# A width-3 convolution of a transformer block: four output tokens from six products instead of two from four

### What is the reference?

```python
# x: (2, 4096, 4096) f32, normalised over the last axis before the block
x = lax.conv_general_dilated(inputs, conv_w, window_strides=(1,), padding='SAME',
                             dimension_numbers=('NWC', 'WIO', 'NWC')) + conv_b   # conv_w: (3, 4096, 3072)
q, k, v = jnp.split(x, 3, axis=-1)          # each 1024 wide
# per-head projections of q, k, v; causal attention in blocks of 128 tokens;
# output projection wo, then proj_w (1024 -> 4096); LayerNorm; residual
...
# then: up_w (4096 -> 8192), relu squared, down_w (8192 -> 4096); fc1/expert/fc2 branch
# scaled by routing weights; LayerNorm; sum; LayerNorm; residual
```

### Which lines change?

Four tokens come from six products (evaluation points 0, infinity, +-0.5, +-1.5) in place of two from four. A phase now has six groups of 16 matmuls of 256 columns. Two of the groups use the taps g0 and g2 as they are; the other four need g0 + a²g2 ± a·g1 for a = 0.5 and 1.5. ScalarE makes the four scaled taps of a phase (`scaled_taps`), VectorE six sums and differences (`forms_a`, `forms_b`), and `conv_out` has eight VectorE operations for a chunk in place of four, after four ScalarE copies in place of two. Eight raw tap slots take the place of six, and six derived ones are added. Conversions between the tap loads come after every 18th load rather than every 6th; more of them are issued later, and six granules of `down_w` are not converted ahead any more.

```diff
 CO_SMALL = 3072
 F_JUNK = 768
...
-R_FORMS = (3840, 36608, 118528, 151296)
+R_FORMS = (3840, 118528)
...
-N_CONVSL = 6
...
+N_CONVSL = 8
...
+N_CDER = 6
...
-TP = 62
+TQ = 31
 NTILE = 9
+NQ = 256
+NF = 6
+PT_A = 0.5
+PT_B = 1.5
...
-CVT_PRE = tuple((f, gr) for f in range(FB) for gr in range(NGR) if f in (0, 7) or gr % 5 in (0, 1, 3) or gr % 10 == 2)
+CVT_PRE = tuple((f, gr) for f in range(FB) for gr in range(NGR) if f in (0, 7) or gr % 5 in (0, 1, 3) or gr == 2)
...
+    a2, b2 = PT_A * PT_A, PT_B * PT_B
+
+    def paired(point, other2, scale):
+
+        return [0.0] + [scale * v for v in (-point * other2, -other2, point, 1.0)] + [0.0]
+
+    rows = np.array([
+        [a2 * b2, 0.0, -(a2 + b2), 0.0, 1.0, 0.0],
+        [0.0, a2 * b2, 0.0, -(a2 + b2), 0.0, 1.0],
+        paired(PT_A, b2, -0.5),
+        paired(-PT_A, b2, -0.5),
+        paired(PT_B, a2, 0.25),
+        paired(-PT_B, a2, 0.25),
+    ], np.float32)
+    t = np.zeros((128, NF, TQ), np.float32)
+    for j in range(TQ):
+        t[4 * j : 4 * j + 6, :, j] = rows.T
+    return t.reshape(128, NF * TQ)
...
             if n == 3:
-                po.wait_ge(sem["an"], 6)
                 po.wait_ge(sem["ax0"], 64)
             if n >= N_CONVSL:
-                q = p - 2
-                po.wait_ge(sem["cp"], 4 * q + (1, 3, 4)[i])
-                if i == 0:
-                    po.wait_ge(sem["cwv"], 3 * q + 1)
+                q, j = (n - N_CONVSL) // 3, (n - N_CONVSL) % 3
+                po.wait_ge(sem["cwv"], NF * q + (4, 3, 4)[j])
+                if j != 1:
+                    po.wait_ge(sem["cp"], NF * q + 1 + j // 2)
             po.dma_start(conv_sl[n % N_CONVSL].rearrange("p (a b) -> p a b", a=16),
                          dwconv[p // 2, i][:, (p % 2) * 16 : (p % 2) * 16 + 16, :]).then_inc(cw[n % N_CONVSL], 16)
-            if n % 6 == 5:
+            if n % 18 == 17:
                 convert(1)
-        po.wait_ge(sem["cp"], 4 * NPH - 7)
         wk3 = wk_sb.rearrange("p (k c) -> p k c", k=WDC)
-        po.dma_start(wk3[:, :, 0:512], dwk.rearrange("k p c -> p k c")[:, :, 0:512]).then_inc(sem["wk"], 16)
-        po.dma_start(wk3[:, :, 512:1024], dwk.rearrange("k p c -> p k c")[:, :, 512:1024]).then_inc(sem["wk2"], 16)
-        po.wait_ge(sem["cp"], 4 * NPH - 3)
+        po.wait_ge(sem["cp"], NF * (NPH - 2) + 1)
+        po.dma_start(wk3[:, 0:4], dwk.rearrange("k p c -> p k c")[:, 0:4]).then_inc(sem["wk"], 16)
+        po.wait_ge(sem["cp"], NF * (NPH - 1) + 1)
+        po.dma_start(wk3[:, 4:8], dwk.rearrange("k p c -> p k c")[:, 4:8]).then_inc(sem["wk2"], 16)
+        po.wait_ge(sem["cp"], NF * (NPH - 1) + 2)
         po.dma_start(wq_sb.rearrange("p (k c) -> p k c", k=WDC), dwq.rearrange("k p c -> p k c")).then_inc(
             sem["wq"], 16)
-        po.wait_ge(sem["cp"], 4 * NPH - 2)
+        po.wait_ge(sem["cp"], NF * (NPH - 1) + 3)
         po.dma_start(wv_sb.rearrange("p (k c) -> p k c", k=WDC), dwv.rearrange("k p c -> p k c")).then_inc(
             sem["wv"], 16)
-        po.wait_ge(sem["cp"], 4 * NPH)
+        po.wait_ge(sem["cp"], NF * NPH)
...
-        convert(6)
+        convert(16)
         po.wait_ge(sem["fm"], unit_at("q", 7, 1) + 1)
         for f in range(4):
             po.dma_start(proj_sb[f], dproj[f]).then_inc(sem[f"pw{f}"], 16)
-        convert(6)
         po.wait_ge(sem["fm"], unit_at("v", 7, 1) + 1)
...
-        convert(6)
+        convert(10)
...
-            if g >= E_UP and (g % 4 == 3 or (g % 4 == 1 and g < E_UP + 112)):
+            if g >= E_UP and (g % 4 == 3 or (g % 4 == 1 and g < E_UP + 120)):
...
+    def conv_out_ps(m, q):
+
+        bank, side = ((0, 0), (0, 1), (1, 0), (2, 0), (1, 1), (2, 1))[q]
+        c0 = (3 * (m % 2) + bank) * 512 + side * NQ
+        return ps8[:, c0 : c0 + NQ]
+
+    def conv_bank(m, b):
+
+        return pbf[3 * (m % 2) + b]
+
+    def der_slot(p, j):
+
+        return conv_der[(4 * p + j) % N_CDER]
+
+    def conv_raw(p, i):
+
+        return conv_sl[(3 * p + i) % N_CONVSL]
+
+    def conv_loaded(eng, p, i):
+
+        n = 3 * p + i
+        eng.wait_ge(cw[n % N_CONVSL], 16 * (n // N_CONVSL + 1))
...
         for p in range(NPH):
             m, kh = p // 2, p % 2
-            for q in range(4):
-                if kh == 0 and m >= 2:
-                    te.wait_ge(sem["cev"], m - 1)
+            if kh == 0 and m >= 2:
+                te.wait_ge(sem["cev"], m - 1)
+            for q in range(NF):
                 if q == 0:
-                    te.wait_ge(cw[3 * p % N_CONVSL], 16 * (3 * p // N_CONVSL + 1))
-                elif q < 3:
-                    te.wait_ge(sem["cwv"], 3 * p + q + 1)
-                w = (conv_sl[3 * p % N_CONVSL], cw2, conv_sl[(3 * p + 1) % N_CONVSL],
-                     conv_sl[(3 * p + 2) % N_CONVSL])[q]
+                    conv_loaded(te, p, 0)
+                elif q == 1:
+                    conv_loaded(te, p, 2)
+                else:
+                    te.wait_ge(sem["cwv"], NF * p + (2, 3, 5, 6)[q - 2])
+                w = (conv_raw(p, 0), conv_raw(p, 2), der_slot(p, 0), der_slot(p, 1), der_slot(p, 2),
+                     der_slot(p, 3))[q]
+                x = forms_lo[:, q] if q < 4 else forms_hi[:, q - 4]
                 for j in range(16):
                     k = kh * 16 + j
-                    it = te.matmul(pbf[conv_bank(m, q)], w[:, j * 128 : (j + 1) * 128],
-                                   forms[q][:, k * 512 : (k + 1) * 512], start=(k == 0), stop=(k == DC - 1))
+                    it = te.matmul(conv_out_ps(m, q), w[:, j * 128 : (j + 1) * 128], x[:, k],
+                                   start=(k == 0 and q in (0, 2, 3)), stop=(k == DC - 1 and q in (1, 4, 5)))
                 it.then_inc(sem["cp"], 1)
...
                 se.wait_ge(sem["atr"], n + 1)
                 b0 = (g % 2) * 2048
-                src = ps8[:, b0 : b0 + 2048].rearrange("p (k c) -> p k c", k=8)[:, :, 0 : 4 * TP]
-                src = src.rearrange("p k (f c) -> p f k c", f=4)
-                for dst, f in ((forms12, 0), (forms34, 2)):
-                    se.activation(dst[:, :, g * 8 : g * 8 + 8, p0 : p0 + c1], src[:, f : f + 2, :, 0:c1],
+                src = ps8[:, b0 : b0 + 2048].rearrange("p (k c) -> p k c", k=8)[:, :, 0 : NF * TQ]
+                src = src.rearrange("p k (f c) -> p f k c", f=NF)
+                for dst, f0, f1 in ((forms_lo, 0, 4), (forms_hi, 4, NF)):
+                    se.activation(dst[:, :, g * 8 : g * 8 + 8, p0 : p0 + c1], src[:, f0:f1, :, 0:c1],
...
-        for m in range(W3C):
-            se.wait_ge(sem["cp"], 8 * m + 6)
+
+        def scaled_taps(p):
+
+            g1, g2 = conv_raw(p, 1), conv_raw(p, 2)
+            conv_loaded(se, p, 2)
+            if p >= 2:
+                se.wait_ge(sem["cp"], NF * (p - 2) + 5)
+            se.activation(der_slot(p, 0), g2, AF.Identity, scale=PT_A * PT_A).then_inc(sem["csc"], 1)
+            conv_loaded(se, p, 1)
+            se.wait_ge(sem["cwv"], NF * p)
+            se.activation(ck1, g1, AF.Identity, scale=PT_B).then_inc(sem["csc"], 1)
+            se.activation(g1, g1, AF.Identity, scale=PT_A).then_inc(sem["csc"], 1)
+            se.wait_ge(sem["cp"], NF * (p - 1) + 3)
+            se.activation(der_slot(p, 2), g2, AF.Identity, scale=PT_B * PT_B).then_inc(sem["csc"], 1)
+
+        def conv_copies(m):
+
+            p = 2 * m + 1
+            se.wait_ge(sem["cp"], NF * p + 2)
             if m >= 1:
                 se.wait_ge(sem["cev"], m)
-            se.activation(c_b, pbf[conv_bank(m, 1)], AF.Identity, bias=convbT[:, m : m + 1],
+            else:
+                se.wait_ge(sem["cbs"], 1)
+            se.activation(c_c0, conv_out_ps(m, 0), AF.Identity, bias=cbias[0][:, m : m + 1],
+                          scale=1.0 / (PT_A * PT_A * PT_B * PT_B)).then_inc(sem["ccb"], 1)
+            se.activation(c_c5, conv_out_ps(m, 1), AF.Identity, bias=cbias[1][:, m : m + 1],
                           scale=1.0).then_inc(sem["ccb"], 1)
-            se.wait_ge(sem["cp"], 8 * m + 7)
-            se.activation(c_c, pbf[conv_bank(m, 2)], AF.Identity).then_inc(sem["ccb"], 1)
+            se.wait_ge(sem["cp"], NF * p + 5)
+            se.activation(c_cp[:, 0:NQ], conv_out_ps(m, 2), AF.Identity, bias=cbias[2][:, m : m + 1],
+                          scale=1.0).then_inc(sem["ccb"], 1)
+            se.activation(c_cp[:, NQ : 2 * NQ], conv_out_ps(m, 4), AF.Identity, bias=cbias[3][:, m : m + 1],
+                          scale=1.0).then_inc(sem["ccb"], 1)
+
+        for p in range(1, NPH):
+            scaled_taps(p)
+            if p % 2 == 0:
+                conv_copies(p // 2 - 1)
+        conv_copies(W3C - 1)
...
-        def conv_weights(p):
-
-            g0, g1, g2 = (conv_sl[(3 * p + i) % N_CONVSL] for i in range(3))
-            for i in range(3):
-                n = 3 * p + i
-                ve.wait_ge(cw[n % N_CONVSL], 16 * (n // N_CONVSL + 1))
-            ve.tensor_tensor(csum02, g0, g2, ALU.add).then_inc(sem["cwv"], 1)
-            ve.wait_ge(sem["cwv"], 3 * p + 1)
```

(148 more changed lines are left out.)

### What did one profiled run look like?

How to read it: one execution, slowest core, us unless ns; L and a number is a source line. 1 busy time by engine, 2 the same in 40 slices (tenths; PEclk the granted TensorE clock), 3 DMA queues, 4 the chain that set the end, 5 groups by cost and what they waited for, 6 DMA issues and landing times.

```text
span 3289.4 us, 51600 instructions; the slowest of 8 cores (3265.5 to 3289.4 us)
## 1 busy us (share of the span) xinstructions
PE 3101.1 (94%) x19298; PEld 1849.5 (56%) x19494; DVE 1828.9 (56%) x2954; ACT 746.8 (23%) x1527; POOL 421.5 (13%) x798
## 2 busy tenths in 40 slices
PE   3799999999989899999999999999999998999993
PEld 2344444444434444444444444448888887888881
DVE  7333333332526564134454444447777789898877
ACT  5200000002536311012222322220211211222213
POOL 0111111111000011111111111111111111111110
PEclk9899999999999899999999999999999999999995
DMA  7688887889698578979999999868889896899984
GB/s 226 104 135 135 135 135 133 135 133 144 91 166 270 147 125 131 149 131 140 142 142 140 144 157 144 144 145 226 209 207 192 218 285 204 222 249 246 241 260 206
DMA packets 158880, 566.39 MB, mean 172 GB/s; under 512 B 19041, under 2 KB 47489, under 8 KB 150658
## 3 DMA queue, kind: packets, MB, share of 16 engines
q0 software_dynamic: 103360, 423.77, 69.6%
q1 hardware_dynamic: 47210, 127.01, 11.6%
q10 hardware_dynamic: 8064, 12.30, 1.8%
HBM read 792.73 MB, written 128.99 MB: 280 GB/s over the span
## 4 chain that ended last, share of the span: by engine, by line
PE 85%; DMA 7%; DVE 5%; issue 3%; ACT 1%; DVEq 0%; ACTq 0%; SPq 0%; POOL 0%; POOLq 0%
PE ps L742 28%; PE ps L980 26%; PE ps L840 20%; PE ps L907 3%; PE ps L951 2%; PE ps L674 2%; DMA pool<-xpad 2%; DMA pool<-projw 1%; DMA moesp<-pool 1%; PE ps L731 1%; DMA pool<-downw 1%; PE ps L662 1%; DVE pool L1291 1%; DMA pool<-downbf 1%; DVE pool L1603 1%
## 5 line engine op out<-in xcount | busy, mean ns | idle before, releaser
L980 PE MATMUL ps<-pool 128*128 128x256 bf16 x8960 | 987.9, 274 | 23.1 <-DVE pool L1603 23.1
L980 PEld LDWEIGHTS ps<-pool 128*128 128x128 bf16 x8960 | 878.1, 98 | 132.9 <-issue 28.0
L742 PE MATMUL ps<-pool 128*128 128x512 bf16 x4280 | 939.2, 379 | 8.3 <-DVE pool L1506 1.9
L742 PEld LDWEIGHTS ps<-pool 128*128 128x128 bf16 x4368 | 427.1, 98 | 519.5 <-issue 6.2
L840 PE MATMUL ps<-pool 128*128 128x512 bf16 x3010 | 662.4, 380 | 4.6 <-DVE pool L1312 1.4
L840 PEld LDWEIGHTS ps<-pool 128*128 128x128 bf16 x3072 | 301.2, 98 | 365.4 <-issue 4.8
L1600 DVE TENSOR_TENSOR pool<-pool 128x1024 bf16<-128x1024 bf16 x320 | 220.5, 689 | 180.0 <-PE ps L980 112.8
L1312 DVE TENSOR_TENSOR pool<-pool 128x2048 bf16<-128x2048 bf16 x48 | 58.8, 1225 | 320.9 <-DMA pool<-wconv 320.9
L641 POOL DMA_DIRECT2D pool<-downbf x260 | 137.5, 529 | 680.4 <-PE ps L980 637.3
L1603 DVE TENSOR_TENSOR pool<-pool 128x1024 bf16<-128x1024 bf16 x320 | 218.6, 683 | 0.6
L1153 ACT ACTIVATE pool<-ps 128x512 f32<-128x512 f32 x156 | 92.9, 597 | 535.9 <-PE ps L742 342.5
(11 more groups left out here) (213 smaller groups left out, 2443.3 us busy)
## 6 DMA issues: line engine op xcount, KB each, us to landing
pool<-downbf POOLq DMA_DIRECT2D x260, 512.0 KB, 7.4
pool<-wconv POOLq DMA_DIRECT2D x144, 512.0 KB, 6.8
downbf<-downw POOLq DMA_DIRECT2D x136, 512.0 KB, 11.0
pool<-upw POOLq DMA_DIRECT2D x128, 512.0 KB, 11.9
pool<-xpad SPq DMA_DIRECT2D x16, 2048.0 KB, 10.2
pool<-downw POOLq DMA_DIRECT2D x60, 512.0 KB, 8.7
pool<-fc1w POOLq DMA_DIRECT2D x32, 512.0 KB, 7.5
x2sp<-pool SPq DMA_DIRECT2D x8, 2048.0 KB, 11.2
```

What stands on the lines that cost most here:

```text
L742: it = te.matmul(pbf[pair_bank(j, i)], w[:, k * 128 : (k + 1) * 128], x[:, k * 512 : (k + 1) * 512], start=(k == 0), stop=(k == 15))
L980: it = te.matmul(pbf[down_bank(f, i)][:, p * 256 : (p + 1) * 256], dfm7[:, 2 * gr + a, fi, p * 128 : (p + 1) * 128], b[:, a, bi], start=(g ...
```

### What were the times without the change?

| | before |
|---|---|
| time, median of 3 runs | 3292.46 us (3291.34 to 3660.29) |
| the profiled execution's own time | 3290.44 us |
| its span | 3289.4 us (slowest of 8 cores; 3265.5 to 3289.4) |
| PE busy | 3101.1 us, 94% |
| DVE busy | 1828.9 us, 56% |
| ACT busy | 746.8 us, 23% |
| granted TensorE clock, mean of the span | 0.977 to 0.981 over the cores |

### What did the forecast say?

The prediction took a serial ScalarE-VectorE tap chain, 12.4 us a phase, to bound the convolution above TensorE's 508 us floor. 3292 - 70 (convolution) - 6 (projection weight) + 2 (f32 granules) = 3218 us, range 3165 to 3258.

### Faster or slower?

Faster: a run takes 2.3% less time than it did.

The kernel takes 3220.32 us (median of 10; before 3293.22 on the same chip). The ratio to before is 0.9766 with a 95% interval of 0.9748 to 0.9785: 2.3% faster, about 77 us. The medians count every run, also those in which the cores of a die had a lower clock (3 of 10 here), and the ratio leaves these out, which is why it gives 77 us and the medians 73. The profiled execution took 3216.98 us, with a span of 3215.9 us on core 1, the slowest (3182.2 to 3215.9), and granted clocks of 0.965 to 0.975.

The account below looks back on a forecast made before the run.

Parts of the forecast that it names:

- TensorE bounds the convolution before, and its floor after is 508 us: Convolution: 3072 matmuls took 662 us with almost no idle; after, 48 phases of 96 at 0.110 us make 508, 154 less.
- A chain of taps binds above that floor, 12.4 us a phase, 592 us in all: Convolution: ScalarE scalings and VectorE sums take 10.3 us a phase, plus 2.1 for conv_out; 592 us against 662.
- That ScalarE waits for `forms_b` before it scales the middle tap, and that `conv_out` stands in the same chain: Convolution: one scaled-tap buffer makes ScalarE await the previous phase's forms_b; conv_out adds 4.2 us every second phase.
- DMA doesn't bind: Convolution: tap loads come not much faster than before, so DMA isn't expected to bind; no size given.
- The moved conversions gain 6 us at the projection weights and cost 2 in the last stage: Behind the convolution: 6 us gained of an 8.8 us projection-weight wait; six more granules read as f32 cost perhaps 2.
- The sum: Whole kernel: 3292 - 70 - 6 + 2 = 3218 us.
- the 70 forecast: Convolution: about 592 us against 662, 70 us less.
- a gain of 4 us was forecast: Behind the convolution: 6 us gained at the projection weight, 2 us lost to f32 granules in the last stage.
- A lower clock in the gaps: Convolution: lower granted clock while TensorE idles, one addition to the longer chain of 13.2 us a phase, 3255 us in all.
- the other side: Convolution: chain longer through slot waits, ScalarE copies and lower clock; 13.2 us a phase, 3255 us; chance within 2%: 0.36.

### Why was the prediction nearly exact, and what it had wrong?

The kernel became 73 us faster by the medians (3293.22 to 3220.32 us) and 77 by the ratio (0.9766), where 3218 us was predicted. **The main cause is that the convolution sends fewer columns through TensorE** (4608 matmuls of 256 instead of 3072 of 512): its matmuls are busy for 527.1 us instead of 662.4, and the convolution takes 568.6 us instead of 665.2. These 97 us are what is left of the 159 that it could have been: a serial chain between ScalarE and VectorE sets the pace of the convolution and keeps 62 us back (506.6 us without it). Behind the convolution 20 us as a mean over the cores, 25 on the slowest, were given back, most of it by the moved conversions of the down weights. The steps:

- *TensorE bounds the convolution before, and its floor after is 508 us.* Right. With either of two edits that shorten the chain its matmuls took 505.6 and 505.5 us and waited 2.2 and 0.9 us.
- *A chain of taps binds above that floor, 12.4 us a phase, 592 us in all.* The mechanism was right, the size was not: phases took 9.9 and 14.0 us in turn, 11.95 on average, and the convolution 568.6. A ScalarE scaling of 2048 elements was taken as 1.9 us and measured 1.91; `conv_out` was taken as 4.2 and measured 4.1. What was too long was the chain of a phase without `conv_out`, 10.3 us for 9.9. VectorE's five operations were added at 1.225 us, but in a row they start every 1.14 us, and ScalarE's two take 3.8 us with the handovers where 4.0 were taken. The same holds for `conv_out`, whose last operations show 0.41 to 0.78 us each and start 0.33 to 0.57 apart.
- *That ScalarE waits for `forms_b` before it scales the middle tap, and that `conv_out` stands in the same chain*, was shown by one run each. Halving the middle tap first, without waiting for the phase before, gave a ratio of 0.9560 and a convolution of 506.6 us; moving `conv_out` into VectorE's wait, with the scalings untouched, gave 0.9583 and 505.1 us.
- *DMA doesn't bind.* Right for this kernel (share 0.83), but it was nearer than was said. With the middle tap halved first the share is 0.99, and with the conversions back in their old places on top the taps come late, ScalarE waits 130 us for them, and 51 us of the convolution's gain are gone (557.8 us for 506.6).
- *The moved conversions gain 6 us at the projection weights and cost 2 in the last stage.* This is the step that failed. The wait for the projection weights did go, 8.8 us, but ten conversions in place of six now go out together with the residual x loads. VectorE waited 32.8 us for those, and the projection's matmuls 12.1 us for VectorE. As a mean over the cores the output projection became 12.4 us longer and the last stage 7.2, 25 on the slowest core. Putting the conversions back alone made the kernel 24 us faster by the ratios (0.9692) and 10 by the traces' spans. Moving them alone in the kernel before made the output projection and the last stage 11 us longer each. Over seven kernels, each with the old or the new convolution, the output projection takes 203 to 207 us where the conversions are in their old places and 214 to 217 where they are moved, and the last stage 1013 to 1016 and 1020 to 1026.
- *The sum.* That it came out to 2 us of the median was luck, as two errors cancel. The convolution gained 27 us more than the 70 forecast; 3 of these are there because 662 us was the matmuls' busy time and the convolution takes 665.2. Behind it a gain of 4 us was forecast, and 20 (mean) to 25 us (slowest core) were lost. A range that held the time doesn't bear out its terms.
- *A lower clock in the gaps* stood only with the other side. The clock did fall (0.97 in the convolution, 527.1 us of matmuls for 505.6) and seems to have cost nothing, since the chain's 9.9 and 14.0 us already account for the whole convolution; no run separates the two. It did mislead a later estimate, which left the matmuls at this slower rate and gave 36 to 45 us for halving the middle tap first; 57 to 68 were measured.

Two statements of the Trainium skill bear on the chain. The page "VectorE: DVE Perf Modes", in its section on the TRN2 errata, puts a ScalarE operation from SBUF at 224 cycles and one for each element at 1.2 GHz. By that 2048 elements are an estimated 1.89 us, and the trace has 1.89 to 1.91. The page "Trainium Architecture — The Big Picture", in its table of the five engines, warns against simple arithmetic on ScalarE, with VectorE up to about three times as fast for an element. The trace agrees. The very first phase of this kernel does the four scalings on VectorE at 0.68 us each (core 1, groups with shapes apart in 90 to 125 us), 2.8 times faster than ScalarE's 1.91:

```profile
L1382 DVE TENSOR_SCALAR pool<-pool 128x2048 bf16<-128x2048 bf16 x1 | 0.7, 684 | 0.0
```

All four scalings on VectorE would add 2.7 us a phase to the 9.1 us that it is busy in 12. That makes an estimated 11.8 us, more than the 10.6 of TensorE's matmuls; it was not tried.

What stays open: which of the moved conversions costs what in the last stage. There the cores differ by up to 40 us within one run, and the six granules read as f32 were not separated from the later issue of the others. With the conversions back in their old places the part behind the convolution still took 8 us more than before, as a mean over the cores.

### What carries over to other kernels?

When a change trades matmul columns for work on other engines, draw the cycle for one step (who waits for whose last result, through which single buffer) and add it up serially: an engine at 60 or 70% can be the bound through its place in a loop. Look first at the order within the loop; one scaling moved ahead of a wait, or one block moved into a wait, was worth about 60 us here without a byte of memory. A transfer that can go anywhere in time still belongs where the DMA engines have room, and that place shifts when a stage becomes faster: the old places of the conversions were 10 to 24 us better with the chain in force and 28 to 41 us worse with the middle tap halved first.

### What did the runs show of the hardware?

- The granted TensorE clock fell in a regular way with waits of 1 to 3 us. In the kernel after TensorE waits in nearly every second phase (20 times in 110 to 660 us, 2.0 us on average), and three stretches of 12 us (about one phase each, columns as above) show the clock down to 0.86 in one. There TensorE had stood still for 2.74 us until 430.61, and the clock is at half, the lower of its two levels (1.2 and 2.4 GHz), from 432 to 434 us.

```profile
400.00:412.00 12.00, 10.94 (x102) 9.59 (x100) 9.12 (x14) 5.32 (x4) 1.58 (x3) 1.00 0.56 102
412.00:424.00 12.00, 12.00 (x113) 10.75 (x111) 9.12 (x9) 10.89 (x10) 1.58 (x3) 1.00 0.96 167
424.00:436.00 12.00, 9.26 (x71) 7.45 (x69) 9.12 (x13) 5.32 (x4) 2.11 (x4) 0.86 0.81 133
```

```profile
430.61 5.65 PE L883 MATMUL ps<-pool 128*128 128x256 bf16 x35 [2.74 <-DVE pool L1414]
```

```profile
431.00:432.00 1.00, 1.00 (x8) 0.78 (x7) 1.00 (x2) 0.31 (x1) 0.84 (x2) 0.65 0.14 8
432.00:433.00 1.00, 1.00 (x7) 0.69 (x5) 0.73 (x1) 1.00 (x1) 0.00 (x0) 0.50 0.72 98
433.00:434.00 1.00, 1.00 (x7) 0.69 (x6) 0.00 (x0) 1.00 (x2) 0.00 (x0) 0.50 1.17 193
```

  The mean there, 0.97 in every stretch of 50 us from 150 to 700 us, is such a short fall to the lower level again and again (the two before it at 336 and 384 us), and not a level between the two. The page "TensorE: Matmul & The Clock Gate" of the Trainium skill tells in its Part 1 of a gate that lowers the clock after idle time; the two kernels without the waits, at 1.00 throughout in 110 to 600 us, agree.
- Loads that turn f32 into bf16 on the way, with some conversions between them, reached 157 GB/s as counted on arrival, in three kernels with shares of 0.97 to 1.02. The f32 source is twice that, an estimated 314 GB/s for each of eight cores at once. The page "DMA: Bandwidth & Descriptors", section Specifications, puts the limit of HBM for a core at about 358 GB/s; the runs came to seven eighths of it.
